# Half the sums of squares move from TensorE to GpSimd, and every engine's order is laid anew

## The diff under test

ScalarE squares 16 tiles an item as before. GpSimd now adds the squares of the two halves of the dimensions, for queries and for keys (`add_squares`, 8 pairs an item, into the first tile of the pair), and TensorE sums the 8 results, in place of 16 tiles. The orders of SyncE, TensorE, VectorE, ScalarE and GpSimd are new, and so is the numbering of the items in them (`x_1` is the item ahead of `x_2`; what was `x_0` on TensorE is `x_1`). The lines taken out of the orders are those of `body` above; the new orders of VectorE, ScalarE and SyncE are left out here.

```diff
@@ -765,6 +765,7 @@
         xs_ready = tally("xs_ready", 2)
         proj_ready = tally("proj_ready", 16)
         sq_done = tally("sq_done", 16)
+        sq_added = tally("sq_added", 2 * UNITS)
         prod_done = tally("prod_done", 16)
         rot_done = tally("rot_done", 4 * UNITS)
         qp_loaded = tally("qp_loaded", 16 * 4 * UNITS)
@@ -810,8 +811,8 @@
         where = {}
 
         def bodies(body):
-            for i in range(-1, ITEMS + 4):
-                body(i, known(i + 1), *(known(i - k) for k in range(5)))
+            for i in range(-1, ITEMS + 6):
+                body(i, known(i + 1), *(known(i - k) for k in range(7)))
 
         @block.sync
         def _(sp):
@@ -923,11 +922,11 @@
                     pe.wait_ge(steps.sem, steps.at(n - 1, STEPS))
                 elif g == 0:
                     pe.wait_ge(consts, 16 * 5)
-                for j in range(TILES):
-                    pe.wait_ge(sq_done.sem, sq_done.at(n, TILES * g + j + 1))
+                for side in range(2):
+                    pe.wait_ge(sq_added.sem, sq_added.at(n, 2 * g + side + 1))
                     for t in range(T):
-                        last = pe.matmul(nq_ps[32 * t:32 * t + 32, 0:P], heads[:, g, j // 2, :], sq[:, j, t * P:(t + 1) * P],
-                                         start=(g == 0 and j == 0), stop=(g == UNITS - 1 and j == TILES - 1), skip_group_check=True)
+                        last = pe.matmul(nq_ps[32 * t:32 * t + 32, 0:P], heads[:, g, side, :], sq[:, 2 * side, t * P:(t + 1) * P],
+                                         start=(g == 0 and side == 0), stop=(g == UNITS - 1 and side == 1), skip_group_check=True)
                 last.then_inc(ns_ready.sem, 1)
 
             def sums_by_token(n):
...
@@ -1024,45 +1023,48 @@
...
                     last = pe.matmul(to_ps[:], w2[:, c, :], hid[:, c, :], start=(c == 0), stop=(c == NC_ - 1))
                 last.then_inc(ffn_ready.sem, 1)
 
+            def body(i, x_ahead, x_0, x_1, x_2, x_3, x_4, x_5, x_6):
+                if x_1 is not None: project(x_1, 0)
+                if x_4 is not None: combine(x_4, 2, 3, 4, 5)
+                if x_1 is not None: project(x_1, 1)
+                if x_2 is not None: spread_norms(x_2, 0); spread_norms(x_2, 1)
+                if x_4 is not None: combine(x_4, 6)
+                if x_1 is not None: project(x_1, 2)
+                if x_4 is not None: combine(x_4, 7)
+                if x_5 is not None: spread_rstd(x_5)
+                if x_4 is not None: combine(x_4, 8, 9, 10)
+                if x_1 is not None: project(x_1, 3)
+                if x_4 is not None: combine(x_4, 11, 12, 13, 14)
+                if x_2 is not None: scores(x_2, 0)
+                if x_1 is not None: square_sums(x_1, 0)
+                if x_4 is not None: combine(x_4, 15)
+                if x_1 is not None: project(x_1, 4)
+                if x_3 is not None: attend(x_3, 0)
+                if x_1 is not None: project(x_1, 5, 6)
+                if x_3 is not None: attend(x_3, 1)
+                if x_1 is not None: project(x_1, 7)
+                if x_2 is not None: scores(x_2, 1)
+                if x_5 is not None: up(x_5, 0)
+                if x_1 is not None: project(x_1, 8, 9); square_sums(x_1, 1)
+                if x_3 is not None: attend(x_3, 2)
+                if x_1 is not None: project(x_1, 10)
+                if x_2 is not None: spread_norms(x_2, 2)
+                if x_1 is not None: project(x_1, 11)
+                if x_5 is not None: up(x_5, 1)
+                if x_2 is not None: spread_norms(x_2, 3)
+                if x_1 is not None: square_sums(x_1, 2); project(x_1, 12)
+                if x_4 is not None: centred(x_4)
+                if x_1 is not None: project(x_1, 13)
+                if x_3 is not None: attend(x_3, 3)
+                if x_1 is not None: project(x_1, 14, 15)
+                if x_5 is not None: up(x_5, 2)
+                if x_2 is not None: scores(x_2, 2); scores(x_2, 3)
+                if x_1 is not None: square_sums(x_1, 3)
+                if x_5 is not None: down(x_5)
+                if x_2 is not None: token_transposes(x_2)
+                if x_1 is not None: sums_by_token(x_1)
+                if x_4 is not None: variance(x_4)
+                if x_3 is not None: combine(x_3, 0, 1)
 
...
@@ -1312,6 +1319,11 @@
                 pool.tensor_tensor(dst[:, 0], low[:, 0], high[:, 1], ALU.subtract).then_inc(rot_done.sem, 1)
                 pool.tensor_tensor(dst[:, 1], low[:, 1], high[:, 0], ALU.add).then_inc(rot_done.sem, 1)
 
+            def add_squares(n, *pairs):
+                for k in pairs:
+                    pool.wait_ge(sq_done.sem, sq_done.at(n, 2 * k + 2))
+                    pool.tensor_tensor(sq[:, 2 * (k % 2)], sq[:, 2 * (k % 2)], sq[:, 2 * (k % 2) + 1], ALU.add).then_inc(sq_added.sem, 1)
+
             def less_max(n, g):
                 pool.wait_ge(s_max.sem, s_max.at(n, g + 1))
                 pool.tensor_tensor(sx[:, g % 2], sx[:, g % 2], smax[:, g % 2].unsqueeze(3).to_broadcast([P, T, 4, SPAN]),
...
@@ -1329,21 +1341,24 @@
...
                 pool.tensor_tensor(sx[:, g % 2], sx[:, g % 2], rsum[:, g % 2].unsqueeze(3).to_broadcast([P, T, 4, SPAN]),
                                    ALU.mult).then_inc(p_ready.sem, 1)
 
+            def body(i, x_ahead, x_0, x_1, x_2, x_3, x_4, x_5, x_6):
+                if x_0 is not None: add_squares(x_0, 1)
+                if x_2 is not None: normal_probs(x_2, 3)
+                if x_0 is not None: rotate(x_0, 0, 0); rotate(x_0, 0, 1)
+                if x_1 is not None: less_max(x_1, 0)
+                if x_0 is not None: add_squares(x_0, 2)
+                if x_1 is not None: scale_scores(x_1, 0)
+                if x_0 is not None: add_squares(x_0, 3); rotate(x_0, 1, 0); rotate(x_0, 1, 1)
+                if x_1 is not None: less_max(x_1, 1)
+                if x_0 is not None: add_squares(x_0, 4, 5); rotate(x_0, 2, 0)
+                if x_1 is not None: normal_probs(x_1, 0)
+                if x_0 is not None: add_squares(x_0, 6); rotate(x_0, 2, 1)
+                if x_1 is not None: scale_scores(x_1, 1)
+                if x_0 is not None: add_squares(x_0, 7)
+                if x_1 is not None: less_max(x_1, 2); normal_probs(x_1, 1); scale_scores(x_1, 2)
+                if x_0 is not None: rotate(x_0, 3, 0); rotate(x_0, 3, 1)
+                if x_ahead is not None: add_squares(x_ahead, 0)
+                if x_1 is not None: less_max(x_1, 3); scale_scores(x_1, 3); normal_probs(x_1, 2)
 
             bodies(body)
```

More of the change, by code:

```diff
@@ L872, in next_up @@
                     load_up(n // B + 1)
[L874 to L883, removed]
+            def body(i, x_ahead, x_0, x_1, x_2, x_3, x_4, x_5, x_6):
+                if x_2 is not None: queries(x_2, 2); next_wqk(x_2, 0)
+                if x_6 is not None: next_up(x_6)
+                if x_2 is not None: next_wqk(x_2, 1); queries(x_2, 3); keys(x_2, 0); keys(x_2, 1)
+                if x_4 is not None: next_mvo(x_4)
+                if x_2 is not None: next_wqk(x_2, 2); next_wqk(x_2, 3)
+                if x_1 is not None: queries(x_1, 0); queries(x_1, 1)
+                if x_2 is not None: keys(x_2, 2); keys(x_2, 3)
             bodies(body)
@@ L1025, in down @@
                 last.then_inc(ffn_ready.sem, 1)
[L1027 to L1065, removed]
@@ L1155, in ffn_sum @@
                 dve.scalar_tensor_tensor(xb, to_ps[:], b2[:, n // B:n // B + 1], xb, ALU.add, ALU.add).then_inc(x2_done.sem, 1)
[L1157 to L1186, removed]
@@ new lines, in body @@
+            def body(i, x_ahead, x_0, x_1, x_2, x_3, x_4, x_5, x_6):
+                if x_1 is not None: products(x_1, 3)
+                if x_3 is not None: prob_blocks(x_3, 2); prob_blocks(x_3, 3)
+                if x_2 is not None: mask_scores(x_2, 0); score_maxima(x_2, 0)
+                if x_4 is not None: attention_sum(x_4)
+                if x_1 is not None: products(x_1, 4, 5, 6, 7)
+                if x_2 is not None: mask_scores(x_2, 1); score_maxima(x_2, 1)
+                if x_5 is not None: gated(x_5, 0)
+                if x_2 is not None: prob_sums(x_2, 0)
+                if x_1 is not None: products(x_1, 8, 9)
+                if x_2 is not None: scale_keys(x_2, 2)
+                if x_1 is not None: products(x_1, 10, 11)
+                if x_5 is not None: gated(x_5, 1)
+                if x_2 is not None: scale_keys(x_2, 3)
+                if x_1 is not None: products(x_1, 12, 13)
+                if x_2 is not None: prob_blocks(x_2, 0)
+                if x_5 is not None: gated(x_5, 2)
+                if x_1 is not None: products(x_1, 14)
+                if x_2 is not None: mask_scores(x_2, 2); score_maxima(x_2, 2); prob_sums(x_2, 1)
+                if x_5 is not None: ffn_sum(x_5)
+                if x_1 is not None: products(x_1, 15)
+                norms(i - 1)
+                if x_2 is not None: prob_blocks(x_2, 1); mask_scores(x_2, 3)
```

(65 more changed lines are left out.)

## The program it belongs to

```python
def attn_layer(x, Wqkv, qs, ksc, Wo):        # 16 heads of 64, on tokens shifted by one in half of the channels
    q, k, v = ...                            # x @ Wqkv, split into heads
    q = l2norm(q) * qs                       # l2norm: t / max(norm(t), 1e-12) over the 64 dimensions of a head
    k = l2norm(k) * ksc
    q = q * cos * scale + rotate_half(q) * sin * scale
    k = k * cos * inv + rotate_half(k) * sin * inv
    out = local_attention(q, k, v)           # windows of 32 queries, each against 64 keys, masked softmax
    return out @ Wo
def ffn_layer(x, g, bln, W1, b1, W2, b2):    # layer norm, then gated GELU with 341 hidden units
    ...
for i in range(6):
    x = attn_layer(shift_tokens(x), ...) + x
    x = ffn_layer(shift_tokens(x), ...) + x
```

## Baseline

| | before |
|---|---|
| median of 3 runs | 3578.46 us |
| its runs | 3573.63, 3578.46, 3988.01 us |
| the profiled execution, its own time | 3566.42 us |
| its span in the trace | 3564.6 us |
| TensorE matmul busy | 3361.7 us (94%) |
| TensorE weight load busy | 1679.6 us (47%) |
| VectorE busy | 2840.3 us (80%) |
| ScalarE busy | 1985.2 us (56%) |
| GpSimd busy | 2161.7 us (61%) |
| granted TensorE clock, mean | 0.982 |

### Its profile

One profiled execution on the slowest core, in us unless ns is written; L12 is line 12 of the kernel. 1 busy time (PEld: TensorE's weight loads), 2 busy tenths in 40 slices (PEclk: granted clock), 3 DMA queues, 4 the chain that ended last, 5 costly groups with the idle time before them and its releaser, 6 DMA issues. The chain is left out here.

```text
span 3564.6 us, 75684 instructions
## 1 busy us (share of the span) xinstructions
PE 3361.7 (94%) x30012; PEld 1679.6 (47%) x30012; DVE 2840.3 (80%) x3289; ACT 1985.2 (56%) x2782; POOL 2161.7 (61%) x1534
## 2 busy tenths in 40 slices
PE   5888877899999999999999999999999999999996
PEld 3222223455555555555555555555555555555543
DVE  6788848888878888888888887888888888888862
ACT  2577763456565555555565655555555656565542
POOL 3223207676767676667767676767676676767650
PEclk7899999999999999999999999999999999999998
DMA  6222123323333332333233333323332333332221
GB/s 215 69 57 62 35 85 85 78 65 72 79 71 79 75 74 68 84 82 81 66 73 81 72 79 75 72 66 84 84 79 66 78 78 71 79 76 70 69 51 48
DMA packets 178254, 270.38 MB, mean 76 GB/s; under 512 B 42480, under 2 KB 67184, under 8 KB 176240
## 3 DMA queue, kind: packets, MB, share of 16 engines
q1 hardware_dynamic: 174160, 251.10, 29.1%
q10 hardware_dynamic: 3744, 14.43, 1.1%
HBM read 44.49 MB, written 19.55 MB: 18 GB/s over the span
## 5 line engine op out<-in xcount | busy, mean ns | idle before, releaser
L1082 DVE SCALAR_TENSOR_TENSOR ly_prod<-ly_pj_ps,ly_few,ly_tables 128x1024 f32<-128x1024 f32 x768 | 954.2, 1264 | 201.3 <-ACT ly_sq L1212 196.9
L1212 ACT ACTIVATE ly_sq<-ly_pj_ps 128x512 f32<-128x512 f32 x768 | 458.8, 598 | 701.1 <-PE ly_pj_ps L919 569.5
L919 PE MATMUL ly_pj_ps<-ly_xs,ly_wqk 128*128 128x512 f32 x1536 | 788.2, 615 | 38.9 <-DVE ly_prod L1082 21.6
L1317 POOL TENSOR_TENSOR ly_sx<-ly_sx,ly_smax 128x1024 f32<-128x1024 f32 x192 | 365.1, 1902 | 613.5 <-DVE ly_smax L1122 613.5
L1000 PE MATMUL ly_to_ps<-ly_u,ly_mvo 128*128 128x512 f32 x1536 | 701.1, 595 | 0.1
L1243 ACT COPY ly_u<-ly_pair_ps 128x1024 f32<-128x1024 f32 x384 | 374.2, 1014 | 236.1 <-PE ly_pair_ps L988 231.7
L1329 POOL TENSOR_TENSOR ly_sx<-ly_sx,ly_rsum 128x1024 f32<-128x1024 f32 x192 | 365.3, 1903 | 189.8 <-DVE ly_rsum L1130 189.8
L919 PEld LDWEIGHTS ly_pj_ps<-ly_xs,ly_wqk 128*128 128x128 f32 x1536 | 268.3, 191 | 405.3 <-issue 316.0
L1000 PEld LDWEIGHTS ly_to_ps<-ly_u,ly_mvo 128*128 128x128 f32 x1536 | 280.8, 190 | 299.6 <-issue 299.6
L988 PE MATMUL ly_pair_ps<-ly_pt,ly_xt 32*128 32x512 f32 x3072 | 386.1, 617 | 12.6 <-ACT ly_u L1243 4.2
L968 PEld LDWEIGHTS ly_pair_ps<-ly_kbd,ly_qp 128*32 128x32 f32 x12288 | 325.7, 110 | 153.4 <-issue 74.6
(11 more groups left out here) (112 smaller groups left out, 4240.4 us busy)
## 6 DMA issues: line engine op xcount, KB each, us to landing
ly_qp<-ly_qr SPq DMA_DIRECT2D x768, 128.0 KB, 2.3
ly_kbd<-ly_kr SPq DMA_DIRECT2D x1536, 64.0 KB, 2.0
ga_parts_dram<-ga_parts SPq DMA_DIRECT2D x16, 384.0 KB, 2.3
ga_qs<-ga_parts_dram SPq DMA_DIRECT2D x96, 64.0 KB
ga_ks<-ga_parts_dram SPq DMA_DIRECT2D x96, 64.0 KB
ly_wqk<-in_wqk SPq DMA_DIRECT2D x24, 256.0 KB, 3.6
ly_mvo<-mvo_dram SPq DMA_DIRECT2D x6, 1024.0 KB, 5.9
mvo_dram<-ga_pt ACTq DMA_DIRECT2D x4, 1024.0 KB, 4.0
```

Of the source, the lines that this page charges most:

```text
L919: pe.matmul(pj_ps[:, j % 2, :], wqk[:, g, j % TILES, :], xs[:, n % 2, WIN:], start=True, stop=True).then_inc(proj_ready.sem, 1)
L1082: dve.scalar_tensor_tensor(prod[:, k], pj_ps[:, j % 2, :].unsqueeze(1).to_broadcast([P, 2, N]), gains[:, n // B, k:k + 1], tables[:, table ...
L1212: act.activation(sq[:, k, :], pj_ps[:, j % 2, :], ACT.Square).then_inc(sq_done.sem, 1)
L1317: pool.tensor_tensor(sx[:, g % 2], sx[:, g % 2], smax[:, g % 2].unsqueeze(3).to_broadcast([P, T, 4, SPAN]), ALU.subtract).then_inc(s_less. ...
```

## Forecast, written ahead of the run

The prediction took TensorE to bound the layers: halving four bursts an item saves 97 us, giving 3481 us, and 10 to 30 us of new waits make it 3495 us. The range was 3465 to 3560 us.

## Timing with the edit

Faster: a run takes 1.3% less time than it did.

| | before | after |
|---|---|---|
| median | 3577.12 us (4 runs) | 3528.56 us (4 runs, 3524.74 to 3530.94) |
| ratio of the runs, 95% interval | | 0.9866 (0.9847 to 0.9886) |
| profiled execution, own time / span | 3566.42 / 3564.6 us | 3527.28 / 3525.5 us |
| instructions in the trace | 75684 | 69882 |
| TensorE matmul busy | 3361.7 us (94%) | 3293.5 us (93%) |

A forecast was written before the change was run, and what follows sets the result against it.

The forecast's parts named there:

- TensorE is the bound: In the layers, TensorE busy for 998.48 of 1000 us at full clock, its matmuls following each other without a gap.
- the additions fit on GpSimd: Eight additions of 1.28 us, 10.2 us an item, raise GpSimd from 42.3 to 52.5 of 59.1 us, 89%.
- the new orders have to fill GpSimd's waits with the additions: GpSimd's idle time falls from 18.8 to 6.6 us an item; additions must fill waits for maxima (12.7) and probability sums (4.0).
- The two tight places: The third burst, without slack, and the projection after the second, waiting for a square only that burst sets free.
- four times 0.5, 2.0 us of 61.1, leave TensorE ... 97 us: Sums of squares on TensorE: half the matmuls of four 1.01 us bursts go, 97 us over 48 items, giving 3481 us.
- what leaves TensorE's list shortens the period: Work taken off TensorE's gapless list of matmuls shortens the 61.10 us item, unless a new wait takes its place.
- the new waits as the only deduction: New waits from the additions take back 0.2 to 0.6 us an item, 10 to 30 us in all, so 3495 us.
- The other side: In-order GpSimd keeps about 11 of 16.7 us of waits: 63.5 us an item, about 3690 us; slower had chance 0.10.

## Looking back

### Why the prediction was right in its direction and gave too much

The prediction said 3495 us, faster by 2.3%; the kernel took 3528.56 us, 1.3% faster, inside the range of 3465 to 3560. The outcome that it held likeliest, faster by over 2% (0.55), did not come; the one within 2% (0.35) did.

**Main cause.** TensorE bounds the layers (busy for 998 of 1000 us before, 992 after), and summing 8 tiles of squares an item in place of 16 takes 72.5 us from it: with the new orders and no additions the kernel took 3594.4 us with 16 tiles and 3521.9 us with 8. The new orders by themselves take 22 us of that back (with 16 tiles and no additions the ratio to the kernel before, 3572.3 us on that chip, was 1.0062). The additions cost about 2.5 us (a ratio of 0.9866 with them and 0.9859 without), which isn't clear of noise. 22 - 72.5 + 2.5 = -48 us.

**Right: TensorE is the bound, and the additions fit on GpSimd.** The prediction counted 52.5 us of work an item for GpSimd, 89% of the time; it was busy for 875 of 1000 us. It said that the new orders have to fill GpSimd's waits with the additions; its waits for maxima fell from 12.7 to 2.4 us an item (80.3 us over 33 items), of which the new orders alone, without additions and with 8 tiles, give about 6 (218.6 us over 33 items). The two tight places that it named cost little: the third burst's weight loads wait 0.17 us an item for an addition, and a projection after the second burst waits 0.17 us for VectorE's product, as it also does in the new orders with 16 tiles and no additions. With the additions taken out, GpSimd's load fell to 707 of 1000 us and the time of the layers (from the first token copy to the last FFN sum) stayed, 2967.6 against 2968.6 us.

**Wrong: "four times 0.5, 2.0 us of 61.1, leave TensorE ... 97 us".** The prediction took half of each of the four bursts, 0.5 us of 1.01, off every item's time. This is the step that failed, and in two ways. The term was mis-sized: half a burst takes 0.57 us of 1.01, because some 0.13 us of a burst doesn't shrink with its length, so 4 x 0.44 x 48 = 84 us were to be had at most, of which 72.5 came. Of the 1.74 us an item by which the bursts shrank in the new orders, 0.32 came back in other steps, 0.20 of them in the last two `scores`. And "what leaves TensorE's list shortens the period" isn't so for every list: in the orders of before, with 8 tiles and no additions, the same 84 us brought only 31 (3540.9 us). There the first burst stood in front of a wait for PSUM slots that ScalarE frees, and another step in front of a wait for VectorE's FFN sum. A busy share of 99.8% said that TensorE never waited; it did not say that it would still not wait with less to do: 53 us of the 84 could not be collected. The Trainium skill, in Perfetto Trace Analysis, section Identifying the Most-Contended Engine, says that the matmul busy share is not a good measure of how close a kernel is to the roofline, because pipelined instructions look smaller in the trace. No run here tests that; what is seen here is another thing that the busy share doesn't tell.

**Wrong: the new waits as the only deduction, "10 to 30 us".** The size was near, the mechanism wasn't. It was meant for waits for the additions, which are almost absent. What was deducted is what the new orders cost for their own sake, with 16 tiles and no additions: 0.19 us an item in the steady part, 9 us in all, where TensorE got two waits of 0.19 and 0.17 us an item that it didn't have; 6 us in filling the pipeline and 7 in emptying it. That this sum came near the deduction is luck. Why fill and drain are slower was not settled by a run.

**The other side, GpSimd keeping 11 us of its waits an item and 3690 us in all,** is what happens without new orders. With the additions each just ahead of its rotation in the old orders the kernel took 4873 us; with the additions moved by hand to where GpSimd had waited, and the other engines as before, 3650 us. In the second GpSimd was idle for 10 us an item (165 of 1000 us) and an item took 62.3 us, near the 11 and 63.5 of the prediction; the waits seen on TensorE there are 1.0 us an item for an addition and 0.6 for a product. So the new orders of all engines are not an extra to this change: they cost 22 us with 16 tiles, are worth 19 us with 8 and no additions, and without them the additions make the kernel slower by 2% to 36%.

### What to carry to other kernels

- On an engine that is full, a shorter step pays only as far as the next step isn't waiting for someone else. Lay the timelines side by side, step by step: what stands just behind the shortened step and whose buffer it takes tells how much of the gain arrives (here 31 of 84 us in the old orders, 72.5 in the new). With orders fixed by hand, price the work removed and the orders around it separately; here they were -72.5 and +22 us.
- Work moved to an engine with time to spare needs a place in that engine's order as well as the time. Eight additions of 1.28 us, on an engine busy for 70%, cost 2.5 us in orders made for them, and 109 or 1332 us in the old orders by where they stood on it, because an engine that works in order delays everything behind a wait, and the engine that it delays comes back as its next wait.

### What the runs showed of the hardware

**The clock makes waits dearer.** In the kernel with the additions ahead of their rotations, stretches of one item show the granted clock fall after TensorE's waits (the clock, as a share of full speed, stands under PEclk):

```profile
core 0: us, PE busy (x) PEld busy (x) DVE busy (x) ACT busy (x) POOL busy (x), PEclk, DMA share, GB/s
2540.00:2553.00 13.00, 13.00 (x164) 6.90 (x162) 11.02 (x12) 8.88 (x11) 4.09 (x3) 1.00 0.47 112
2554.00:2559.00 5.00, 0.38 (x8) 0.11 (x8) 1.37 (x2) 0.00 (x0) 5.00 (x4) 0.69 0.60 162
2559.00:2565.00 6.00, 5.52 (x17) 2.40 (x18) 3.48 (x3) 3.39 (x4) 2.88 (x3) 0.69 0.35 87
2565.00:2574.00 9.00, 3.83 (x73) 2.33 (x75) 8.30 (x9) 1.34 (x3) 7.09 (x5) 0.94 0.01 3
2574.00:2581.00 7.00, 3.99 (x30) 3.16 (x27) 0.00 (x0) 1.14 (x3) 6.86 (x5) 0.50 0.45 109
2581.00:2588.00 7.00, 7.00 (x13) 3.38 (x14) 4.76 (x13) 2.44 (x3) 1.22 (x2) 0.60 0.01 3
```

After 9 us in which TensorE worked for 3.83, the clock stood at 0.50, the lower of its two levels (1.2 of 2.4 GHz). The first five heads of `combine`, 4.37 us in the kernel before, took 6.86 us at 0.60. The item took 28.4 us more than in the same orders without additions (88.75 against 60.37), of which 19.9 are waits of the bursts' matmuls for GpSimd (448.7 us in 2000). Of the 8.5 that remain, some 6 are in steps just behind these waits that do the same work in more time, such as this one with its 2.5 us.

**GpSimd and VectorE do not disturb each other here.** With the additions GpSimd was 167 us busier in 1000, and VectorE's product took 1273 ns on the mean with them and without them in the new orders (1264 in the old); an addition took 1281 ns beside the 1278 of a rotation before. The Trainium skill, in SBUF — State Buffer, section SBUF: two separate sides, says that GpSimd and VectorE contend for a shared port pair only while VectorE runs a two-port mode or has two inputs in SBUF. The product reads one of its two large inputs from PSUM, and the trace agrees.

**A burst has a fixed part.** A burst of 32 of the narrow matmuls (128x32) took 0.98 to 1.02 us from its start to that of the next step, one of 16 took 0.55 to 0.58. So sixteen take 0.43 to 0.44 us, and 0.12 to 0.15 us of a burst don't shrink with its length. The matmuls change their shape on both sides of it; whether that is the reason was not tested.
